# A recurrent block with two layer norms: means taken out of the weights, and another order of the last block's work

**Profile.** The page is one execution under the profiler, slowest core; times in us unless marked ns, Lnnn a source line. Parts: engine busy times, 40 slices in busy tenths (PEclk is TensorE's granted clock), DMA queues, the critical chain, the costliest instruction groups (busy, mean ns, idle before and its releaser), DMA issues.

```text
span 292.4 us, 20832 instructions
## 1 busy us (share of the span) xinstructions
PE 262.1 (90%) x8666; PEld 127.0 (43%) x8666; DVE 188.7 (65%) x858; ACT 108.3 (37%) x608; POOL 13.6 (5%) x49
## 2 busy tenths in 40 slices
PE   8899989999999999998999999999999999999994
PEld 5344444444444444444444444444443444444443
DVE  1346666666667667666667666667666667666775
ACT  2333343433334333333343333433334333333430
POOL 2000000000000000000000000000000000000012
PEclk9999999999999999999999999999999999999999
DMA  2310000230000000000000000000000000000000
GB/s 74 101 40 6 15 11 11 87 147 0 9 9 9 9 9 0 9 9 11 9 9 1 8 9 9 9 9 9 0 9 9 9 9 9 0 9 9 9 13 20
DMA packets 6355, 5.44 MB, mean 19 GB/s; under 512 B 705, under 2 KB 5954, under 8 KB 6210
## 3 DMA queue, kind: packets, MB, share of 16 engines
q1 hardware_dynamic: 5906, 4.98, 5.5%
q10 hardware_dynamic: 432, 0.20, 0.2%
HBM read 3.08 MB, written 2.10 MB: 18 GB/s over the span
## 4 chain that ended last, share of the span: by engine, by line
PE 59%; ACT 29%; issue 11%; DVE 0%; POOLq 0%; POOL 0%; DVEq 0%
ACT h L276 29%; PE pre_odd L313 26%; PE pre_even L313 25%; PE gate_ps L313 5%; PE warm_ps L313 1%; PE down_ps L313 0%; POOLq L54 0%; PE up_ps L313 0%; POOL root L262 0%; PE pre_even L342 0%; PE mix_even L313 0%; DVE y L757 0%; PE mix_odd L313 0%; DVE mean_var L741 0%; DVE x_T L783 0%
## 5 line engine op out<-in xcount | busy, mean ns | idle before, releaser
L276 ACT ACTIVATE h<-pre_odd 128x8 f32<-128x8 f32 x260 | 46.1, 177 | 87.9 <-PE pre_odd L313 87.9
L313 PE MATMUL pre_odd<-h,wc 128*32 128x8 f32 x2080 | 64.8, 187 | 12.9 <-ACT h L276 0.2
L276 ACT ACTIVATE h<-pre_even 128x8 f32<-128x8 f32 x251 | 44.5, 177 | 84.7 <-PE pre_even L313 84.7
L313 PEld LDWEIGHTS pre_odd<-h,wc 128*32 128x32 f32 x2080 | 41.1, 108 | 79.9 <-ACT h L276 78.2
L313 PE MATMUL pre_even<-h,wc 128*32 128x8 f32 x2008 | 62.4, 186 | 12.6
L313 PEld LDWEIGHTS pre_even<-h,wc 128*32 128x32 f32 x2008 | 39.6, 108 | 77.6 <-ACT h L276 76.0
L313 PE MATMUL up_ps<-x_T,wgu 128*32 128x128 f32 (+1 forms) x768 | 38.4, 273 | 0.0
L313 PE MATMUL down_ps<-wd,hid 128*32 128x128 f32 x744 | 37.3, 274 | 0.0
L313 PE MATMUL gate_ps<-x_T,wgu 128*32 128x128 f32 (+1 forms) x768 | 30.1, 273 | 0.0
L663 DVE SCALAR_TENSOR_TENSOR gt<-th,gate_ps 128x384 f32<-128x384 f32 x31 | 17.2, 553 | 17.7 <-ACT th L281 17.7
L281 ACT ACTIVATE th<-gate_ps 128x128 f32<-128x128 f32 x93 | 25.3, 272 | 0.0
(11 more groups left out here) (129 smaller groups left out, 256.0 us busy)
## 6 DMA issues: line engine op xcount, KB each, us to landing
out<-y SPq DMA_DIRECT2D x32, 64.0 KB, 1.5
x_sb<-x_t SPq DMA_DIRECT2D x1, 1536.0 KB, 7.1
wgu_int<-w_gate_up SPq DMA_DIRECT2D x1, 384.0 KB, 3.0
x_sb<-x_t SPq DMA_DIRECT2D x1, 256.0 KB, 3.1
wd_int<-w_down SPq DMA_DIRECT2D x1, 192.0 KB, 2.4
wc<-w_chain SPq DMA_DIRECT2D x2, 64.0 KB, 2.4
wo<-w_out SPq DMA_DIRECT2D x1, 128.0 KB
x_sb<-x_t SPq DMA_DIRECT2D x1, 128.0 KB, 2.5
```

What stands on the lines that cost most here:

```text
L276: nc.scalar.activation(h[:, parity, i * BATCH:(i + 1) * BATCH], z(k, i, parity), TANH).then_inc(h_ready, 1)
L313: last = nc.tensor.matmul(out[c:c + COLS, :], lhsT[:, c:c + COLS], rhs, start=start, stop=stop, skip_group_check=True)
```

**Starting point.**

| what | value |
| --- | --- |
| time, median of 3 (lowest to highest) | 293.94 us (293.87 to 294.14) |
| the profiled execution: its own time, its span | 294.08 us, 292.4 us |
| span up to the last chain step's result (start of the projection that reads it) | 283.81 us |
| from there to the end of the span | 8.6 us |
| busy: TensorE, VectorE, ScalarE, GpSimd | 90%, 65%, 37%, 5% |
| granted TensorE clock, in each stretch read | 1.00 |
| VectorE idle before the copy of `WoC_T` (10.04 us) | 3.65 us |
| VectorE idle before block 0's `gt` (20.57 us) | 3.15 us |
| issue of the load of `wo` | 4.1 us |
| first use of `wo` by TensorE | 9.6 us |

**Task.**

```python
h = tanh(h_prev @ A.T + u_t @ B.T) + sp_t      # 512 steps, state 8 x 128, u = x Wi.T + bi, sp = x Ws.T + bs
a = x + (h @ C.T) @ Wo.T + bo                  # [8, 512, 128]
x1 = (a - mean(a)) / sqrt(var(a) + 1e-5)       # over the last axis
g, u = x1 @ (w_gate / 127).T, x1 @ (w_up / 127).T    # int32 weights, 384 x 128
f = x1 + (silu(g) * u) @ (w_down / 127).T      # 128 x 384
out = (f - mean(f)) / sqrt(var(f) + 1e-5)
```

**Change tried.** Wo, bo, the residual's identity and `w_down` get their column means taken out at the start, so that both sums that are normed have mean zero. `EARLY` goes from 96 to 72. In the last block the sum of the first norm is made in rows and, by products of its own, also turned (`last_sum_T`). The roots come as a row: TensorE multiplies a broadcast `root` column by the identity. The late 56 columns' gate and up are computed from the sum that is not yet scaled (`late_raw`), copied out by ScalarE, and scaled by VectorE. Three variances come from ScalarE's Square with an accumulated sum, where epsilon is a 129th column. The norms of block 30 and of block 29's second norm have GpSimd's power in place of Newton steps. Some products of the last block move to earlier chain steps, and the early columns' gate is put behind the last chain step's product. The diff leaves out declarations and removed lines that stand in the listing above.

```diff
@@ constants
+EARLY = 72
 LATE = BLK - EARLY
-TAIL_WARM = 3
+TAIL_WARM = 4
+EPS_COLUMN = (D * EPS) ** 0.5
 WARM = 512
 COLS = 32
 HEAD = 40
@@ gpsimd, after the copies
+            def power(n, rows, var):
+                nc.gpsimd.tensor_tensor(root[0:rows, n:n + 1], var, minus_half[0:rows, :],
+                                        ALU.pow).then_inc(root_ready, 1)
+            for n, rows in enumerate((BLK, BLK, EARLY)):
                 pool.wait_ge(var_ready, n + 1)
+                power(n, rows, mean_var[0:rows, n, 1:2])
+            for n, rows in enumerate((LATE, BLK, BLK)):
+                pool.wait_ge(squares_ready, n + 1)
+                power(3 + n, rows, square_sum[0:rows, n, :])
...
@@ scalar, after the chain of block LAST - 1
+            for i in range(STEPS):
+                chain_tanh(LAST, i, 1)
+                if 9 <= i < 9 + HT:
+                    gate_tanh(LAST - 1, i - 9)
+            def square_sums(n, rows, v):
+                nc.scalar.activation(squares[0:rows, n, :], v, SQUARE, scale=D ** -0.5,
+                                     accum_out=square_sum[0:rows, n, :]).then_inc(squares_ready, 1)
             act.wait_ge(gate_ready, LAST + 1)
             nc.scalar.activation(th[:, :, 0:EARLY], gate_ps[:, 0:HT * BLK].rearrange(
                 "p (j n) -> p j n", j=HT)[:, :, 0:EARLY], TANH, scale=0.5).then_inc(th_ready, 1)
+            act.wait_ge(mix_ready, LAST + 2)
+            square_sums(0, LATE, late_sum)
+            act.wait_ge(raw_ready, 1)
+            nc.scalar.activation(raw[:], late_raw.rearrange("p (j n) -> p j n", j=2 * HT),
+                                 COPY).then_inc(raw_copied, 1)
+            act.wait_ge(down_ready, LAST)
+            square_sums(1, BLK, down_ps[:, 0:D + 1])
+            act.wait_ge(scaled_ready, 1)
+            nc.scalar.activation(th_late[:], scaled[:, 0:HT, :], TANH, scale=0.5).then_inc(th_ready, 1)
+            act.wait_ge(down_ready, LAST + 1)
+            square_sums(2, BLK, last_down[:, 0:D + 1])
...
@@ tensor
+            def early(out, weights, j):
+                return mm(out[:, j * BLK:j * BLK + EARLY], weights, x1_T[:, 0:EARLY], start=True, stop=True)
+            def late(n, weights):
+                return mm(late_raw[:, n * LATE:(n + 1) * LATE], weights, sum_T[:, EARLY:BLK],
+                          start=True, stop=True)
+            def spread_roots(out, n, rows):
+                return mm(out, root[:, n:n + 1].to_broadcast([BLK, D]), ident[:, 0:rows], start=True, stop=True)
+            def eps_column(out):
+                return mm(out[:, D:D + 1], row0[:], out_bias[:, D:D + 1], start=True, stop=True)
...
             for i in range(STEPS):
                 chain_step(LAST, i, 1)
...
                 if i == 5:
+                    mm(last_sum_T, out_bias[:, 0:D], ones[:], start=True, stop=False)
+                    turn_x1(LAST - 1, 0)
                 if i == 6:
+                    mm(last_sum_T, mix_x_T[:], x_last, start=False, stop=False)
+                    mm_rows(mix(1), row0[:], out_bias[:, 0:D], EARLY, start=True, stop=False)
                 if i == 7:
                     gate(LAST - 1, 0)
                     gate(LAST - 1, 1)
+                if i == 8:
+                    gate(LAST - 1, 2)
+                    mm_rows(mix(1), x_last[:, 0:EARLY], mix_x_T[:], EARLY, start=False, stop=False)
                 if i == 9:
+                    mm_rows(mix(1), early_h, WoC_T[:], EARLY, start=False, stop=True).then_inc(mix_ready, 1)
+                    mm(last_sum_T[:, 0:EARLY], WoC_T[:], early_h, start=False,
+                       stop=True).then_inc(sum_T_ready, 1)
+                if i == 10:
+                    up(0)
+                    up(1)
+                if i == 11:
+                    up(2)
+                    mm_rows(late_sum, row0[:], out_bias[:], LATE, start=True, stop=False)
                 if i == 12:
+                    mm_rows(late_sum[:, 0:D], x_last[:, EARLY:BLK], mix_x_T[:], LATE, start=False, stop=False)
+                    pe.wait_ge(y_ready, LAST)
+                    eps_column(down_ps)
+                    residual(LAST - 1)
                 if i == 13:
+                    pe.wait_ge(root_ready, 3)
+                    spread_roots(early_roots, 2, EARLY).then_inc(roots_spread, 1)
                 if i == 14:
+                    keep_warm(WARM)
                 if i == 15:
+                    pe.wait_ge(x1T_copied, LAST + 1)
+                    for j in range(HT):
+                        last = early(gate_ps, gate_w[j], j)
+                    last.then_inc(gate_ready, 1)
             pe.wait_ge(h_ready, SEQ)
+            mm_rows(late_sum[:, 0:D], late_h, WoC_T[:], LATE, start=False, stop=True).then_inc(mix_ready, 1)
+            mm(last_sum_T[:, EARLY:BLK], WoC_T[:], late_h, start=False, stop=True).then_inc(sum_T_ready, 1)
+            pe.wait_ge(hid_ready, LAST)
+            for j in range(HT):
+                last = early(up_ps, up_w[j], j)
+            last.then_inc(up_ready, 1)
+            pe.wait_ge(sum_T_copied, 1)
+            for n, weights in enumerate(gate_w + up_w):
+                last = late(n, weights)
+            last.then_inc(raw_ready, 1)
             for j in range(HT):
                 down(LAST - 1, j)
+            pe.wait_ge(root_ready, 4)
+            spread_roots(late_roots, 3, LATE).then_inc(roots_spread, 1)
             for _ in range(TAIL_WARM):
                 keep_warm(384)
+            eps_column(last_down)
+            pe.wait_ge(x1T_copied, LAST + 2)
             mm(last_down[:, 0:D], x1_T[:], ident[:], start=True, stop=False)
             for j in range(HT):
                 pe.wait_ge(hid_ready, LAST + 2 + j)
+                last = mm(last_down[:, 0:D], hid_last[:, j, :], wd[:, j * D:(j + 1) * D],
                           start=False, stop=(j == HT - 1))
             last.then_inc(down_ready, 1)
@@ vector, start
+            def without_mean(v, n):
+                rows = v.shape[0]
+                at = signal(nc.vector.bn_stats(mean_stats[0:rows, n, :], v))
+                dve.wait_ge(dve_step, at)
+                at = signal(nc.vector.bn_aggr(mean_of[0:rows, n, :], mean_stats[0:rows, n, :]))
+                dve.wait_ge(dve_step, at)
+                return nc.vector.tensor_scalar(v, v, mean_of[0:rows, n, 0:1], None, ALU.subtract)
+            dve.wait_ge(wo_loaded, 32)
+            without_mean(Wo_T, 0).then_inc(centred, 1)
+            bo_centred = signal(without_mean(bo_sb[:], 1))
...
@@ after wgu
+            wd_scaled = signal(nc.vector.tensor_scalar(wd[:], wd_int[:], SCALE, 0.5, ALU.mult, ALU.mult))
+            wd_tiles = wd[:].rearrange("p (j n) -> p j n", j=HT)
             norm1(0, 0)
             copy_x1T(0, 0)
+            dve.wait_ge(dve_step, wd_scaled)
+            at = signal(nc.vector.tensor_reduce(wd_mean[:], wd_tiles, mybir.AxisListType.X, ALU.add))
+            dve.wait_ge(dve_step, at)
+            at = signal(nc.vector.tensor_scalar(wd_mean[:], wd_mean[:], -1.0 / D, None, ALU.mult))
+            dve.wait_ge(dve_step, at)
+            nc.vector.tensor_tensor(wd_tiles, wd_tiles, wd_mean[:].to_broadcast([D, HT, D]),
+                                    ALU.add).then_inc(weights_ready, 1)
             hidden(0)
             norm1(1, 1)
...
@@ vector, end
             def last_stats(n, rows, v):
+                at = signal(nc.vector.bn_stats(stats_eps[0:rows, n, 0:6], v))
+                dve.wait_ge(dve_step, at)
+                nc.vector.bn_aggr(mean_var[0:rows, n, :], stats_eps[0:rows, n, :]).then_inc(var_ready, 1)
+            def times_root(dst, v, n):
                 dve.wait_ge(root_ready, n + 1)
+                return nc.vector.tensor_tensor(dst, v, root[:, n:n + 1].to_broadcast([BLK, D]), ALU.mult)
+            def by_tiles(roots, tiles, columns):
+                return roots.rearrange("p (j n) -> p j n", j=1).to_broadcast([D, tiles, columns])
+            dve.wait_ge(mix_ready, LAST)
+            last_stats(0, BLK, mix(0))
+            times_root(x1[:, 0, :], mix(0), 0).then_inc(x1_ready, 1)
+            dve.wait_ge(down_ready, LAST - 1)
+            last_stats(1, BLK, down_ps[:, 0:D])
             copy_x1T(LAST - 1, 0)
+            dve.wait_ge(y_stored[1], 16 * (NBLK // 2 - 2))
+            times_root(y[:, 1, :], down_ps[:, 0:D], 1).then_inc(y_ready, 1)
             dve.wait_ge(mix_ready, LAST + 1)
+            last_stats(2, EARLY, mix(1)[0:EARLY, :])
+            dve.wait_ge(sum_T_ready, 1)
+            early_sum = signal(nc.vector.tensor_copy(sum_T[:, 0:EARLY], last_sum_T[:, 0:EARLY]))
             gated = gated_tiles(LAST - 1)
+            dve.wait_ge(dve_step, early_sum)
+            dve.wait_ge(roots_spread, 1)
+            nc.vector.tensor_tensor(x1_T[:, 0:EARLY], sum_T[:, 0:EARLY], early_roots,
+                                    ALU.mult).then_inc(x1T_copied, 1)
             hidden_tiles(LAST - 1, gated)
+            dve.wait_ge(sum_T_ready, 2)
```

(91 more changed lines are left out.)

90 lines of the change are left out of this document (18 added, 72 removed).

**After the run.** The edit hardly moved the run time (+0.20%).

The changed kernel takes 294.67 us (median of 12 runs, 294.06 to 295.31), the kernel before beside it 294.08 us (12 runs, 293.87 to 294.38): 1.0020 times as long, 95% interval 1.0012 to 1.0028. That is 0.59 us slower, where 0.4 us faster was forecast. The runs of the changed kernel also spread over 1.25 us, those of before over 0.5 us. The profiled execution took 294.92 us with a span of 293.2 us (before: 294.08 and 292.4 us). The granted TensorE clock is 1.00 from 281 to 292 us in this trace, as before, so the last block's products ran at the same clock in both.

The account below looks back on a forecast made before the run. The recurrence was taken to set the time up to 283.8 us, leaving only the 8.6 us behind the last chain step; 0.25 + 0.2 - 0.05 = 0.4 us less gave 293.5 us, range 293.0 to 294.2.

Parts of the forecast that it names:

- only the 8.6 us behind the last step can move: Up to 283.8 us the recurrence sets the time, unaffected by the change; only the stretch behind the last chain step can change.
- The last down products 0.25 us sooner: Behind the last chain step: residual starts at 287.4 us, down at 287.6, about 0.25 us sooner than before.
- The raw products: Last block, ahead of the row of roots: six raw products of 56 columns take about 0.65 us in place of 0.2.
- the way to the row of roots: Behind the last chain step: after early up, raw products and down on TensorE, the row comes only at about 286.1 us.
- the old path: Behind the last chain step before the change: root, diagonal, turn, gate, tanh, hidden, down, norm; last down products at 287.88 us.
- The list of operations from there to the last down: VectorE scales gate and up (0.3 us each), multiplies (0.3), scales x1 (0.2), makes hidden tiles; down at 287.6 us.
- The last norm 0.15 us shorter: At the end: one Square (0.3 to 0.4 us) replaces statistics and moments, 0.2 us less; last multiplication may take 0.05 more.
- the way to the slow side: Separate accumulator read or function table change, and VectorE's list holding hidden tiles until 288.2: 0.5 us later, 294.4 us.
- The start is free: At the start: VectorE's extra means of Wo, bo and w_down fit into idle stretches of over 3 us, costing nothing.

Follow-up runs that it names:

- the change, second trace: The changed kernel run once more, unchanged, against the kernel before: 294.78 us, 1.0021 (1.0012 to 1.0031).

**Why the prediction was wrong.**

The forecast was 293.5 us, 0.4 us faster, with 293.0 to 294.2 us as range. Measured were 294.67 us, 0.59 us slower.

**The main cause: TensorE's instructions come too slowly for the new last block.** The change puts more and smaller products closer together there: 48 loads with as many products of 56 columns for the raw gate and up, 24 of each for the early gate directly behind the last chain step, products for the transposed sum, the row of roots and the epsilon column. From the first load of one block of 256 instructions to the first load of the next, TensorE took 3.46 us in four pairs of crossings of the new last block and 3.67 to 3.73 us in four others, though it was ready for it after 2.5 to 3.4 us. So TensorE stands still for 0.24 to 0.44 us in the middle of the raw products, in three traces of the change (two of it unchanged, one without the three new waits of block 0), and in some runs in the last block's chain as well. In the kernel before the packets with TensorE's instructions start 3.6 to 4.5 us apart in the last block, so it asks for them no faster, and no such stop is there. The granted clock is 1.00 up to the last product in every trace, so it isn't the clock. With the time from the last chain tanh to the last y, and TensorE's gap in it (the idle time ahead of a weight load, for which no engine, transfer or semaphore was waited: the profile calls it issue), the runs read:

| kernel | last tanh to last y, us | gap in it, us | stretch without what the gap cost, us |
| --- | --- | --- | --- |
| before (also with its program shifted by 64 and by 128 instructions) | 6.48 | none | 6.48 |
| the change | 6.72 | 0.44 | 6.28 |
| the change, second trace | 6.51 | 0.24 | 6.27 |
| the change without the new waits of block 0 | 6.69 | 0.42 | 6.27 |
| the change, shifted by 64 instructions | 6.65 | 0.34 and 0.14, which cost 0.16 and 0.21 | 6.28 |
| the change, shifted by 128 instructions | 7.56 | 1.27 | 6.29 |
| the change with 60 instructions fewer in the last block | 7.02 | 0.69 | 6.33 |

The gap moved from product to product by the number of instructions that was added or taken away. In five of the six traces of the change the stretch grew by the gap's length. With the shift by 64 it is less direct: the first gap fell among the early up products and cost only 0.16 us of its 0.34 (start of the last residual behind the last tanh: 4.20 us, against 4.48 - 0.44 = 4.04 in the first trace of the change), and the second, among the loads of that residual, cost 0.21 us (from there to the last y: 2.45 us against 2.24). Without these costs the stretch is 6.27 to 6.33 us in all six. Shifted by 128 instructions the change took 295.46 us with all its work the same, most of the loss from a gap of 1.27 us; the kernel before, shifted by 64 or 128, kept its time (1.0003, 0.9994 to 1.0012, in both). Shifted by 64 the change took 295.41 us in the median of six executions; its trace, at 294.71 us, shows only part of that.

**"The new slots of the last block hold no more products than others that did not delay a chain step. So only the 8.6 us behind the last step can move."** This is the step that failed, and with it the sum, which has no term for the supply of instructions on either side of the last chain step. It compared the products of single slots, while what runs out is instructions over a stretch of 3.5 us. Of the two traces of the change and the one without the new waits, one has a chain step of 1.02 us in place of 0.545 in the last block, and the other two have one of 0.59. One has another gap at 27 us, in which a step took 1.16 us. Mean over the three: 0.16 us in the stretch behind the chain (0.24, 0.03, 0.21), 0.19 us in the last block's chain (0.05, 0.47, 0.05) and 0.2 us from the gap at 27 us (0.61 once): 0.55 us, against 0.59 us between the medians. Three traces are few, so the split is rough. Stops that come in some executions only would also widen the spread of the changed kernel; that is argued, not shown. In the shifted versions a chain step of the last block was held too (0.92 us at 280.3 us with the shift by 128, 0.73 us at 280.9 us with the shift by 64). The gap at 27 us is of the same kind: the packet with the next block of instructions came 2.1 us behind the crossing ahead of it, and 1.3 us in the second trace, which has no gap there.

**The last down products 0.25 us sooner.** This term came out at nothing even apart from the supply. In the trace they start 288.86 - 284.14 = 4.72 us behind the last tanh, before 287.88 - 283.58 = 4.30 us. Without the 0.44 us gap it would be 4.28: no gain from the new order, where 0.25 was forecast. The raw products alone were sized right (0.65 us forecast, 0.65 us for 48 loads where no gap fell among them). What was sized short is the way to the row of roots: the scaling, which waits for the roots behind the raw and down products, starts 2.86 us behind the last tanh when the gap is taken off (287.44 - 284.14 - 0.44), in place of the forecast 2.5 us (286.1 - 283.58). Part of it is a wait of 0.16 us ahead of the raw products, for VectorE's copy of the transposed sum, that the forecast did not name. The 0.2 us that it sets beside them, for the old path's 24 products of 32 columns, is the pace of their weight loads (286.37 to 286.56 us); the products took 0.40 us. The sum does not use it. The list of operations from there to the last down then took 1.42 us where 1.5 was forecast.

**The last norm 0.15 us shorter (0.2 less, 0.05 more).** Right in size. From the start of Square to that of the power are 0.44 us (289.77 to 290.21), against 0.61 us from statistics to power: 0.17 us. Square does need a separate read of its accumulator, 0.19 us, but it overlaps Square's end, so this part of the way to the slow side was real and cheap. The last multiplication took 0.29 us as before. ScalarE loads its function table once, at 2.2 us, as before.

**The start is free.** Right in the median of the kernel before: with the centring of the weights alone the kernel before took 294.07 us beside 294.05 us, with the three new waits alone 294.05 us. Whether the added work there has a part in the late packet ahead of 27 us is not shown.

**The way to the slow side (294.4 us, by VectorE's list and the accumulator)** came near the time for another reason, so that is luck; VectorE's list took 1.42 us, no longer than the forecast's 1.5.

What stays open: why the packet ahead of 27 us is late and why the gap in the last block's chain comes in some executions only, why the way from crossing to crossing is 3.46 us at some and 3.73 us at others, and what the 0.7 us are by which the median with the shift by 64 lies above its own profiled execution. A version with the new order and a supply that keeps up wasn't found, so no time without gaps was measured: taking 60 instructions out of the last block moved the crossings to a worse place (294.95 us). That such a version would gain the 0.2 us (6.48 against 6.3 us) is worked out, not measured.

**What to carry to other kernels.**

In a tail or a short straight stretch that TensorE paces, count its instructions, not only its columns. A weight load and a product are two, and an fp32 product in two passes is four: 24 matmuls of 56 columns were 96 instructions in 0.65 us, when 256 took 3.46 us to come. An idle stretch ahead of a weight load in the middle of one product, put down to issue, is the sign; shift the program by a known number of instructions, and if the gap moves by as many, it is the supply. A change that splits work finer or pulls it forward can lose there what it gains on the dependency chain.

**What was not expected of the hardware.**

- TensorE's instructions arrive in packets of 16.4 KB. In the last block, where it had to wait for one, the next block's instructions started 2.3 to 2.7 us after the start of its packet (284.0 to 286.34, 285.0 to 287.73, 283.3 to 285.93, 282.3 to 284.87 us), while a packet itself takes about 1 us (14 packets, 0.3% of 16 engines' span). Most packets there began 1.0 to 1.2 us behind the crossing ahead of them, the latest 1.7 us.
- The two gaps of the kernel with 60 instructions fewer stand exactly 128 loads and 128 products apart, and so do the two in the last block of the changed kernel's second trace and the three of its version shifted by 64 instructions.
- Work that is the same to the last column can differ by 0.7 us in the median (294.67 and 294.78 us against 295.41 and 295.46 us) by where its instructions stand, in part for a reason that no trace shows, while another version of the same kernel doesn't react to that at all (294.26 and 294.19 us).
- ScalarE's Square with an accumulated sum over 129 columns took 0.28 us, and its separate read of the accumulator 0.19 us started 0.17 us behind it.
